# Half passes, 64-row operand pairs and compact denominators in a two-image attention and expert kernel

**Profile.** One profiled execution on the slowest core, in us unless ns is written; L12 is line 12 of the kernel. 1 busy time (PEld: TensorE's weight loads), 2 busy tenths in 40 slices (PEclk: granted clock), 3 DMA queues, 4 the chain that ended last, 5 costly groups with the idle time before them and its releaser, 6 DMA issues. The chain is left out here.

```text
span 797.2 us, 11401 instructions; the slowest of 8 cores (758.0 to 797.2 us)
## 1 busy us (share of the span) xinstructions
PE 670.6 (84%) x3891; PEld 387.0 (49%) x3891; DVE 453.4 (57%) x915; ACT 347.4 (44%) x733; POOL 303.1 (38%) x329
## 2 busy tenths in 40 slices
PE   4497999998999898999999979789678968948941
PEld 2344544544545343444343433443227967948940
DVE  5492757476467677687648637678254734311512
ACT  2304443542453444554554524435364834615710
POOL 8501323326152332563346216548640052060034
PEclk9857999997999899999999989879798995966985
DMA  4993380130140600045002530000300023120022
GB/s 105 197 212 73 74 166 0 47 106 0 45 75 1 109 12 1 2 128 96 2 1 66 96 106 1 1 14 14 104 0 1 15 64 101 29 63 18 27 71 59
DMA packets 41091, 45.96 MB, mean 58 GB/s; under 512 B 5946, under 2 KB 31978, under 8 KB 41034
## 3 DMA queue, kind: packets, MB, share of 16 engines
q1 hardware_dynamic: 37962, 40.65, 22.9%
q0 software_dynamic: 3072, 4.58, 2.1%
HBM read 11.00 MB, written 9.18 MB: 25 GB/s over the span
## 5 line engine op out<-in xcount | busy, mean ns | idle before, releaser
L1241 DVE TENSOR_REDUCE part_max<-ps 128x1 f32<-128x512 f32 x384 | 241.4, 685 | 127.1 <-PE ps L519 124.4
L927 ACT ACTIVATE probs<-pe 128x512 f32<-128x512 f32 x384 | 207.6, 596 | 234.2 <-PE pe L538 131.9
L851 POOL TENSOR_TENSOR sums<-probs 128x512 f32<-128x512 f32 x144 | 186.1, 1315 | 290.5 <-ACT probs L927 194.2
L519 PE MATMUL ps<-k_main,q_main 96*128 96x512 f32 x256 | 103.3, 489 | 18.2 <-DVE part_max L1241 9.4
L538 PE MATMUL pe<-q_main,k_main 97*128 97x512 f32 x256 | 102.9, 443 | 13.8 <-DMA q_main<-max_rows 7.1
L551 PE MATMUL pv_ps<-probs,v 128*32 128x512 f32 x768 | 104.9, 619 | 0.0
L519 PEld LDWEIGHTS ps<-k_main,q_main 96*128 96x128 f32 x256 | 49.2, 207 | 87.9 <-issue 52.0
L1109 ACT ACTIVATE probs<-pe,bias 128x128 f32<-128x128 f32 x184 | 52.5, 370 | 74.7 <-PE pe L713 44.0
L538 PEld LDWEIGHTS pe<-q_main,k_main 97*128 97x128 f32 x256 | 49.5, 200 | 53.6 <-issue 27.3
L888 POOL DMA_INDIRECT sorted_x<-tn,slot_at x32 | 37.3, 1165 | 77.1 <-issue 77.1
L897 POOL DMA_INDIRECT y_tok<-sorted_y,slot_at x32 | 30.3, 947 | 93.6 <-DMA sorted_y<-y_sb 84.4
(11 more groups left out here) (236 smaller groups left out, 802.6 us busy)
## 6 DMA issues: line engine op xcount, KB each, us to landing
sorted_x<-gn_avg SPq DMA_DIRECT2D x2, 1472.0 KB, 8.8
sorted_y<-y_sb SPq DMA_DIRECT2D x10, 256.0 KB
k_main<-onehot SPq DMA_DIRECT2D x2, 1024.0 KB, 8.4
k_rest<-onehot SPq DMA_DIRECT2D x2, 1024.0 KB, 13.0
w_raw<-in_L_ffn_W SPq DMA_DIRECT2D x1, 2048.0 KB, 9.4
q_main<-gn_avg SPq DMA_DIRECT2D x2, 768.0 KB, 5.7
q_rest<-gn_avg SPq DMA_DIRECT2D x2, 768.0 KB, 5.7
x_slots<-sorted_x SPq DMA_DIRECT2D x2, 768.0 KB, 5.6
```

Of the source, the lines that this page charges most:

```text
L519: done(name, pe.matmul(bank, qs[0:ROW_MAX, h, xb * P:(xb + 1) * P], ks[0:ROW_MAX, h, cols(yh)], start=True, stop=True))
L851: pool.tensor_tensor(sums[:, h, :], probs[:, 0, h, :], probs[:, 1, h, :], ALU.add).then_inc(summed, 1)
L927: nc.scalar.activation(out_, expo.bank(name), func, **more).then_inc(expo.read(name)[0], 1)
L1241: drained(name, v.tensor_reduce(part_max[:, n, yh:yh + 1], full(name), AX_X, ALU.max))
```

**Old kernel.**

| what | before |
|---|---|
| median of 3 runs | 810.74 us (809.42 to 812.42) |
| span of the profiled execution, slowest core | 797.2 us |
| TensorE busy | 670.6 us (84%) |
| VectorE busy | 453.4 us (57%) |
| ScalarE busy | 347.4 us (44%) |
| GpSimd busy | 303.1 us (38%) |
| reciprocals of the denominators, VectorE, 48 pieces | 41.2 us, 915 ns each |
| sums over keys, TensorE, 480 records | 66.0 us |

**Computes.**

```python
x = x + conv_attention(_gn(x))        # 4 heads of 32, 1024 tokens, logits + relative positions (width and height)
t = _to_tokens(x)
t = t + search_attention(_ln_t(t))    # S=8 searches, R=2 retrievals, DH=16
t = t + experts(_ln_t(t))             # 8 experts, 128 -> 512 -> 128, top 2
# search attention
search_attn = softmax(einsum('bsid,bsjd->bsij', sq, sk))
retrieved = einsum('bsij,brjd->bsird', search_attn, rv)
rk = retrieved @ wk_ret
retrieval_attn = softmax(einsum('bsid,bsird->bsir', rq, rk))
out = einsum('bsir,bsird->bsid', retrieval_attn, retrieved) @ w_out
# experts: w holds the softmax of the two highest router logits / 2.5
out = out + w[:, e:e + 1] * (gelu(xf @ W1[e] + b1[e]) @ W2[e] + b2[e])
```

**Modification.** The unit of work is the half (12 of them), with the steps, maxima and pieces spread anew. The operands of the searches have 49 rows rather than 97, and two heads share the 128 rows of a tile, at rows 0 and 64, so that their matmuls follow each other on different rows. The denominators are written compactly: for each 128 queries a matmul of 128 columns, with a selecting matrix, fills its own 8 rows of the head's 32; one reciprocal of 128x128 per half replaces four, and a new piece spreads the result over 128x512 with matmuls. The third buffer of exponentials and the second buffer of sums are declared, but FIRST_SEARCH = UNITS leaves them unused. `wk_ret` is folded into `wq_r` once. In the expert blocks the first product is one plain float32 matmul in place of three float32r ones, with one copy of the expert's weights in place of two and one copy of the rows in place of two. The first weights and rows are copied before the attention ends, the layer norm of image 1 before routing is on GpSimd, and the gates come from a tanh.

```diff
+HALVES = ((0, 0, 0), (0, 0, 1), (1, 0, 0), (1, 0, 1), (0, 1, 0), (0, 1, 1), (0, 2, 0), (0, 2, 1),
+          (1, 1, 0), (1, 1, 1), (1, 2, 0), (1, 2, 1))
+UNITS = len(HALVES)
+FIRST_SEARCH = UNITS
+PAIR_ROWS = 64
+def probs_of(u, n):
+    return n % 2 if u < FIRST_SEARCH else (u * BLK + n) % 3
+def sums_of(u, pair):
+    return 0 if u < FIRST_SEARCH else (u * PAIRS + pair) % 2
...
             def max_scores(u, n):
...
+                banks = [fill(f"top{u}_{n}_{e}") for e in range(2)]
+                for e, bank in enumerate(banks):
+                    rows = slice(e * PAIR_ROWS, e * PAIR_ROWS + ROWS2)
+                    done(f"top{u}_{n}_{e}", pe.matmul(bank, q2[im][g - 1][rows, j, xb * P:(xb + 1) * P], k2[im][g - 1][rows, j, cols(yh)],
+                                                      start=True, stop=True))
...
             def scores(u, yb, heads):
...
+                for h in heads:
+                    j, e = divmod(h, 2)
+                    rows = slice(e * PAIR_ROWS, e * PAIR_ROWS + ROWS2 + 1)
+                    bank = expo_fill(f"exp{u}_{yb}_{h}")
+                    pe.matmul(bank, k2[im][g - 1][rows, j, keys], q2[im][g - 1][rows, j, cols(xh)],
+                              start=True, stop=True).then_inc(expo.full(f"exp{u}_{yb}_{h}")[0], 1)
...
             def add_denominators(data, first=False, last=False):
-                for h in range(GH):
-                    ins = pe.matmul(den_ps[h * 32:(h + 1) * 32, :], ones_col[:], data[:, h, :], start=first, stop=last)
+                for b in range(HALF // P):
+                    for h in range(GH):
+                        ins = pe.matmul(den_ps[h * 32:(h + 1) * 32, 0:P], den_sel[:, b, :], data[:, h, b * P:(b + 1) * P],
+                                        start=first and b == 0, stop=last and b == HALF // P - 1)
                 ins.then_inc(den_done, 1)
+            def spread(u):
+                bank = fill(f"spread{u}")
+                pe.wait_ge(den_drained, u + 1)
+                for b in range(HALF // P):
+                    for h in range(GH):
+                        ins = pe.matmul(bank[h * 32:(h + 1) * 32, b * P:(b + 1) * P], spread_sel[:, h * (HALF // P) + b, :], rden[:],
+                                        start=True, stop=True)
+                done(f"spread{u}", ins)
...
             def up(v):
...
-                    pe.matmul(bank[:, rows], w_hi[v % W_AHEAD][:, rows], hi, start=True, stop=False)
-                    pe.matmul(bank[:, rows], w_hi[v % W_AHEAD][:, rows], lo, start=False, stop=False)
-                    ins = pe.matmul(bank[:, rows], w_lo[v % W_AHEAD][:, rows], hi, start=False, stop=True)
+                    ins = pe.matmul(bank[:, rows], w_copy[v % W_AHEAD][:, rows], xt[c % 2][:, at], start=True, stop=True)
...
             def invert(u):
+                dve.wait_ge(den_done, (u + 1) * DENS)
+                v.reciprocal(rden[:], den_ps[:, 0:P]).then_inc(den_drained, 1)
```

More of the change, by code:

```diff
@@ L57, with half_of @@
 ROWS2 = 3 * DH
-TRAIN = ((0, 0), (1, 0), (0, 1), (0, 2), (1, 1), (1, 2))
-GROUPS = len(TRAIN)
+PAIR_ROWS = 64
[3 more added lines that the diff above has]
+FIRST_SEARCH = UNITS
+def half_of(im, g, xh):
+    return HALVES.index((im, g, xh))
 MAX_USES = GH * BLK // 2
 MAX_COUNTS = (
[6 rows of a table removed]
[L76 to L82, removed]
@@ L85, in maxima_end, with maxima @@
[L85 to L90, removed]
[12 rows of a table added]
+assert sum(map(sum, MAX_COUNTS)) == MAX_USES * (UNITS - 1)
+def maxima(u, n):
+    before = sum(map(sum, MAX_COUNTS[:u])) + sum(MAX_COUNTS[u][:n])
+    return [(1 + k // MAX_USES, k % MAX_USES) for k in range(before, before + MAX_COUNTS[u][n])]
+def maxima_end(u, n):
+    u, n = (u, n - 1) if n else (u - 1, BLK - 1)
+    return next((of for of, use in maxima(u, n) if use == MAX_USES - 1), None) if u >= 0 else None
@@ L132, with probs_before, sums_before @@
 DENS = PAIRS + 2
-LATE_NORM = (1, 2)
-VALUE_PARTS = 4
+DEN_PART = 32 // (HALF // P)
+def probs_of(u, n):
+    return n % 2 if u < FIRST_SEARCH else (u * BLK + n) % 3
+def probs_before(u, n):
+    for s in range(u * BLK + n - 1, -1, -1):
+        if probs_of(*divmod(s, BLK)) == probs_of(u, n):
+            return divmod(s, BLK)
+    return None
+def sums_of(u, pair):
+    return 0 if u < FIRST_SEARCH else (u * PAIRS + pair) % 2
+def sums_before(u, pair):
+    for k in range(u * PAIRS + pair - 1, -1, -1):
+        if sums_of(*divmod(k, PAIRS)) == sums_of(u, pair):
+            return divmod(k, PAIRS)
+    return None
 class Ring:
@@ L233, in build @@
         at_stack = [[at for _, at in stack_places[im]] for im in range(IMAGES)]
[L234 to L242, removed]
+        probs_two = new("probs", [P, 2, GH, HALF])
+        sums_one = new("sums", [P, GH, HALF])
+        hidden = probs_two[:, :, 0, :]
+        in_q_rest0 = at_stack[0][2]
+        probs = [probs_two[:, 0], probs_two[:, 1], new("probs_third", [P, GH, HALF], at=in_q_rest0)]
+        sums = [sums_one, new("sums_second", [P, GH, HALF], at=in_q_rest0 + 4 * GH * HALF)]
+        PAIR_BYTES = 4 * 2 * TOK
+        q2, k2 = ([[new(f"{name}{im}{g}", [P, 2, TOK], F32R, at=at_stack[im][g] + part * PAIR_BYTES) for g in range(2)]
+                   for im in range(IMAGES)] for part, name in enumerate(("q_pairs", "k_pairs")))
+        w1_sb = new("w1_sb", [P, EXPERTS, FF], at=at_stack[0][0])
+        w2_sb = new("w2_sb", [P, EXPERTS, FC, P], at=at_stack[0][1])
         raw = at_stack[1][0]
@@ L288, in build, with pv_sb_of @@
         out_sb = [in_unit(f"out{im}", (9, 12)[im]) for im in range(IMAGES)]
[L290 to L297, removed]
+        values_first, values_later = (in_unit(f"pv_sb{n}", at, (P, HALF)) for n, at in enumerate((3, 13)))
+        wout_rep = new("wout_rep", [P, 2, P], at=unit[13] + 2048)
+        b2_sb = new("b2_sb", [SIDE + EXPERTS, P], at=unit[13] + 3072)
+        gate_w = [new(f"gate_w{im}", [P, BLK, EXPERTS], at=unit[13] + 3584 + 256 * im) for im in range(IMAGES)]
+        def pv_sb_of(u):
+            return values_later if u else values_first
         gn_stats = new("gn_stats", [P, 2, 6])
@@ L376, in build @@
         stack2_in = [[sems(f"stack2_{im}{g}_in", GH) for g in range(2)] for im in range(IMAGES)]
-        nought_ready, nought_in = sem("nought_ready"), [sems(f"nought_{im}_in", 2) for im in range(IMAGES)]
+        nought_ready = sem("nought_ready")
         max_ready, max_in = sem("max_ready"), sem("max_in")
@@ L499, in relative, with max_scores @@
                     done(f"{name}{im}{k}", ins)
[L501 to L507, removed]
+            def max_scores(u, n):
+                im, g, xh = HALVES[u]
+                if g == 0:
+                    h, xb = n // (BLK // 2), xh * BLK // 2 + n % (BLK // 2)
+                    if xh == 0 and n % (BLK // 2) == 0:
                         if h == 0:
@@ new lines, in scores, with add_values @@
+                    return
+                for h in heads:
+                    j, e = divmod(h, 2)
+                    rows = slice(e * PAIR_ROWS, e * PAIR_ROWS + ROWS2 + 1)
+                    bank = expo_fill(f"exp{u}_{yb}_{h}")
+                    pe.matmul(bank, k2[im][g - 1][rows, j, keys], q2[im][g - 1][rows, j, cols(xh)],
+                              start=True, stop=True).then_inc(expo.full(f"exp{u}_{yb}_{h}")[0], 1)
+            def add_values(u, yb):
+                im, g, _ = HALVES[u]
+                pe.wait_ge(*expo.read(f"exp{u}_{yb}_{GH - 1}"))
+                if yb == 0 and u:
+                    pe.wait_ge(pv_copied, u)
@@ L558, in add_denominators, with add_pair @@
                 ins.then_inc(den_done, 1)
-            def step(t, n):
-                if n % BLK == 0:
-                    pe.wait_ge(max_in, 16 * (2 * t + n // BLK + 1))
-                if n == 0 and TRAIN[t][1] == 0:
-                    pe.wait_ge(rest1_in[TRAIN[t][0]], REST1)
-                this, xh_max, uses = maxima(t, n)
-                tops = list(uses)
+            def add_pair(u, pair):
+                pe.wait_ge(summed, (u * PAIRS + pair + 1) * GH)
+                if pair == 0 and u:
+                    pe.wait_ge(den_drained, u)
+                add_denominators(sums[sums_of(u, pair)], first=(pair == 0))
@@ new lines, in spread, with step @@
+            def spread(u):
[6 more added lines that the diff above has]
+                done(f"spread{u}", ins)
+            def step(u, yb):
+                im, g, xh = HALVES[u]
+                if yb == 0:
+                    pe.wait_ge(max_in, 16 * (u + 1))
+                    if g == 0 and xh == 0:
+                        pe.wait_ge(rest1_in[im], REST1)
+                tops = maxima(u, yb)
@@ L582, in step @@
-                a_top()
-                if n > 0:
-                    add_values(t, n - 1)
-                elif t > 0:
-                    add_values(t - 1, STEPS - 1)
+                pair_step = yb in range(3, BLK, 2)
+                scores(u, yb, (0, 1))
+                a_top()
+                if pair_step:
```

(163 more changed lines are left out.)

494 lines of the change are left out of this document (204 added, 290 removed), and 29 rows, old and new, of tables (MAX_COUNTS, PLAN).

**Estimate beforehand.** The prediction took TensorE to set the pace in the searches, with waits keeping them above its bound. From 811 us, searches gave -70, convolution spreads +4 and expert blocks -16: about 729 us, range 692 to 768.

**After the run.** The kernel now needs 5.5% less time.

The changed kernel takes 770.58 us (median of 4 executions, 763.31 to 776.34) and the kernel before 811.58 us beside it. The ratio is 0.9446, 95% interval 0.9328 to 0.9564. It is taken over the executions in which no die ran longer at a lower clock, the medians over all executions. The median lies 2.6 us above the top of the forecast range and 42 us above the forecast itself; the ratio, applied to the forecast's 811 us, gives 766 us, inside the range by 2 us.

The account below looks back on a forecast made before the run.

Parts of the forecast that it names:

- TensorE sets the pace of a full stretch: Searches and expert blocks: TensorE is the limiting engine, busy 294.5 of 325 us in the searches and full in the blocks.
- the expert blocks: Expert stage: 16 records in place of 20 take a block from 2.5 to 2.0 us, 23 us less over 46 blocks.
- The fear that a third is taken back: Expert blocks: of 23 us less perhaps 16 stay, since image 1's sorting chain must now arrive sooner.
- the small matmuls: Searches: eight spreads of 32 records cost 1.1 us each, 9 us in all; small denominator matmuls cost about what long ones did.
- half of a tile's busy time goes: Searches: two heads side by side halve 0.39 us maximum and 0.36 us score tiles, 96 us less of TensorE.
- a step of 3.9 to 4.1 us over all 64 steps: Searches: 3.9 to 4.1 us a step over 64 steps gives 255 us in place of 325, 70 us less.
- 4 us of spreads only: Convolution halves: unchanged except that their spreads add 4 us.
- two buffers and one sum: Searches: the third step waits for GpSimd's four additions of 1.32 us, putting two steps at 6.5 us or more.
- The feared path: Searches: pairs run one after another, waits stall TensorE, clock falls below 0.91; 825 us results. Slower by over 0.5%: chance 0.05.

**Why the prediction was right in direction and too large.**

**The main cause.** Most of the gain that is left at the end, 22.8 of 35 us, comes from the first product of the expert blocks, made as one plain float32 matmul in place of three float32r ones. Put into the kernel before alone, with the copies that feed it, it took that kernel from 801.8 to 779.0 us: 22.8 us. The whole change gave those 35 us in the same kind of measurement (801.3 to 765.9 us), and 45 us in the first one (0.9446 of 811.6 us). The rest is what is left of a larger gain in the searches, where two heads on different 64-row parts of TensorE run side by side. With all instructions kept, but both heads of a pair on the same rows, the same undisturbed half of the searches (512 queries of one group of heads, at a clock of 1.00 throughout) took 34.4 us in place of 29.6 us (35.0 us in the kernel before), and only TensorE's busy time changed, 33.29 against 26.77 us. Eight such halves would have given 43 us. The searches gave 16 us, and with the 7.5 us that the convolution halves lost the attention gave 9 us. In every traced execution the cores of one die are held up in the expert stage, as told further below, and the time is that of the slowest core. On the other die the median span went from 761.2 us to 743.1 us with the expert product alone, and to 744.1 us with the whole change (741.0 us when it ran again): there the rest gained next to nothing.

**Right: TensorE sets the pace of a full stretch.** The prediction took TensorE as the pace of the searches and of the expert blocks. In the undisturbed half, 6.5 us less of TensorE's work made the half 4.8 us shorter.

**Right in mechanism, small in size: the expert blocks.** The prediction had 2.5 us a block fall to 2.0 us, 23 us over 46 blocks, and 16 of them stay. A block at full clock went from 2.19 to 1.76 us, 20 us over 46 blocks; the 2.5 us had been read from a stretch with a mean clock of 0.89. 22.8 us came with this edit alone. The fear that a third is taken back was about right: TensorE's busy time in the blocks fell by 26.5 us with this edit alone and the stretch by 19.4 us, by 26.6 and 18.3 us with the whole change. The sorting chain of image 1 was not shown to be the reason.

**Right: the small matmuls.** Spreading the compact reciprocals takes 32 records of 32 columns. It was put at 1.1 us a half from records of the same shape, and measured 1.1 us in the undisturbed half; the cut-up sums cost 3.2 and 2.1 us there for 96 and 64 records, which is 1.07 us for 32, as the long ones did for 8.

**Wrong in size: half of a tile's busy time goes.** The prediction halved 0.39 us of a maximum tile and 0.36 us of a score tile and counted 96 us. In the trace, at full clock, one tile alone takes 0.50 us and two on the same rows 0.73 us, so the second one adds only 0.23 us. On different rows two take 0.50 us: what goes is these 0.23 us a pair, or 0.12 us a tile, and not half of 0.36 us. Over the whole kernel the measured saving was 0.12 us for a maximum tile and 0.09 us for a score tile, some 54 us over 512 tiles. The Trainium skill, TensorEngine Tiling (Array Packing), section Theoretical Speedup, has up to 2 times for a contraction of at most 64; this trace has 1.5 times for a pair (0.73 to 0.50 us). The same page, section Key Properties, says that changing the tiling mode drains TensorE. The trace fits that without showing a drain as such: the first weight load of the eight 32-column value records starts 0.36 us after the last one of the maximum tiles, and the weight load of the next pair 0.84 us after the last one of the value records. The kernel before has the same gaps, 0.36 to 0.37 and 0.84 us, so the pairs did not bring them.

**Wrong: a step of 3.9 to 4.1 us over all 64 steps, in place of 5.1.** This is the step that failed most. The undisturbed half did get there, 29.6 us or 3.7 us a step. But it came from 35.0 us, or 4.4 us a step, not from 5.1. The 329 us of the searches were eight times 35.0 us and 49 us more, in halves with pieces of other work, with waits and at a lower clock, and the prediction read the whole as TensorE's pace since TensorE was busy for 91% of it. After the change they are eight times 29.6 us and 76 us more. So 27 us of the 43 us were lost again: TensorE's idle time in the searches grew from 31 to 51 us, and its mean granted clock fell from 0.94 to 0.89. The forecast was 70 us, and 16 us came.

**Missed: the waits that the new plan brings.** The largest was shown by taking it away. In the change, the maxima of the seventh half stand in the DMA queue behind all 50 stacking transfers of image 1, which go out one each 0.62 us; TensorE waited 13.1 us for them. With this one transfer put between the two groups, the half before fell from 49.6 to 35.2 us and the kernel from 765.9 to 753.7 us. The convolution halves, where the prediction expected 4 us of spreads only, ended 7.5 us later: the last of them took 60.7 us in place of 40.6, the one before it 47.8 in place of 58.8. With the query projection of image 0 one step earlier, besides the maxima's edit, the last one took 54.0 us where it had taken 58.4, both as medians of eight cores; the rest of its growth is open. In the sixth search half TensorE waits twice 5 us for VectorE. The first time VectorE runs the 30 small instructions of a layer norm in its own order before it drains the next maximum tile, the second time the choice of the experts, another chain of small instructions; that is read from the trace and was not tested.

**Not a floor: two buffers and one sum.** The prediction put two steps at 6.5 us or more because the third step waits for GpSimd's four additions, which are 5.3 us by its own 1.32 us each; its 255 us follow from neither figure. With the third buffer of exponentials and the second of sums in use, the undisturbed half took 29.7 us in place of 29.6 and the kernel 767.5 us in place of 765.9. The additions overlap the steps; the undisturbed pair of steps takes 7.4 us.

**The feared path was real.** The prediction's way to a slower kernel was pairs that run one after the other, with a clock below 0.91 and 825 us. With both heads of a pair on the same rows the kernel took 853.6 us beside 801.8 us of the kernel before, and the mean granted clock in its searches was 0.77. So without the side-by-side pairs the change would have been a loss.

**What to carry to other kernels.**

Before a stage's mean pace is used, cut the stage at a mark that comes once in each repeat, and compare the shortest repeat with the mean: what a faster inner step gives is read from the shortest, and the rest is other work, waits and lower clock, which a new plan can make longer as well as shorter. The busy time of one short matmul is not what leaving it out gives back; look in the timeline for one alone and for two in a row, and take the difference. In one DMA queue, a small transfer that the next stage waits for belongs ahead of the many that are needed later.

**What the runs showed of the hardware.**

**A busy TensorE stayed at the lower clock.** With pairs on the same rows, TensorE was busy for 11 of the 20 us from 370 to 390 us, then for all 30 us from 388 to 418 us and was granted 0.50 (1.2 GHz) throughout, then 0.78 and 1.00. The change itself, after a wait of 13 us, was back at 1.00 in its second window:

```profile
350.00:360.00 10.00, 0.00 (x0) 0.00 (x0) 0.00 (x0) 0.00 (x0) 0.00 (x0) 0.62 0.62 106
360.00:370.00 10.00, 8.01 (x66) 3.12 (x66) 5.58 (x9) 4.53 (x9) 1.85 (x2) 0.70 0.41 138
370.00:380.00 10.00, 9.91 (x113) 4.44 (x114) 8.52 (x16) 6.45 (x12) 7.91 (x7) 1.00 0.22 82
```

The instructions are the same and only the rows differ. The long stay is seen on six of the eight cores with the pairs on the same rows and on none with the pairs side by side; on the two other cores that half took 37.2 us in place of some 52. Why the return took longer there was not tested. The whole-kernel effect of the pairs, 88 us, is therefore larger than the tiles' own time.

**While GpSimd scatters or gathers, one die stands nearly still and the other does not.** In the expert stage GpSimd issues 16 indirect transfers twice, over some 20 us each time. In the change, on the slowest core (core 1):

```profile
640.00:650.00 10.00, 2.32 (x13) 2.14 (x12) 2.70 (x9) 1.15 (x4) 7.78 (x8) 0.62 0.24 79
650.00:660.00 10.00, 3.40 (x16) 3.11 (x16) 0.85 (x2) 2.18 (x8) 2.88 (x3) 0.50 0.28 85
...
680.00:700.00 20.00, 4.46 (x32) 3.71 (x30) 0.17 (x1) 1.83 (x6) 12.29 (x13) 0.76 0.18 46
```

On core 4, on the other die, in the same execution:

```profile
680.00:700.00 20.00, 20.00 (x182) 20.00 (x181) 6.17 (x14) 13.05 (x44) 14.24 (x15) 1.00 0.31 80
```

GpSimd (fifth busy figure) is at the same work on both. On core 4 TensorE is busy for all 20 us; on core 1 TensorE, ScalarE and VectorE do little until the transfers are out, and the profile names nothing on this core that releases them. In the kernel before it is the same die: over the two groups of transfers TensorE was busy for 22.5 of 41.5 us on core 0 and for 42.1 of 42.1 us on core 4. All eight traced executions, of every kernel here, show one die held up and the other not, and which one it is differs between them. So GpSimd's transfers alone do not stop TensorE. In these stretches (640 to 660 and 680 to 700 us) the queues that load instructions moved nothing on core 1 and five packets on core 4. About 20 us of TensorE's time are lost so on the slowest core, before (19 us) and after (23 us), and the change does not remove them. The cause, and what picks the die, was not tested.
